# Attention weights scaled before their transposes, a deeper pipeline over head pairs, and the LSTM's h turned by plain matmuls

**Profile.** How to read it: one execution, slowest core, us unless ns; L and a number is a source line. 1 busy time by engine, 2 the same in 40 slices (tenths; PEclk the granted TensorE clock), 3 DMA queues, 4 the chain that set the end, 5 groups by cost and what they waited for, 6 DMA issues and landing times.

```text
span 3353.4 us, 59279 instructions
## 1 busy us (share of the span) xinstructions
PE 3116.5 (93%) x22704; PEld 1671.3 (50%) x22704; DVE 1838.7 (55%) x2669; ACT 1427.5 (43%) x2752; POOL 312.7 (9%) x841
## 2 busy tenths in 40 slices
PE   8539999999998999999999999999999998999996
PEld 4225653333795553333696553333497563333396
DVE  3675764444366774444356774444455775444445
ACT  2636542222466552222356653222356653222354
POOL 0010001111100001111100001111200000111100
PEclk9759999999998999999999999999999999999998
DMA  3001000000001001000001001000001000000000
GB/s 142 0 7 51 3 30 14 0 0 0 1 1 58 3 2 42 0 0 0 0 1 57 2 3 42 0 0 0 0 1 58 2 2 25 0 0 0 0 1 20
DMA packets 6881, 47.49 MB, mean 14 GB/s; under 512 B 672, under 2 KB 1320, under 8 KB 5032
## 3 DMA queue, kind: packets, MB, share of 16 engines
q1 hardware_dynamic: 6696, 44.85, 3.4%
HBM read 43.24 MB, written 1.61 MB: 13 GB/s over the span
## 4 chain that ended last, share of the span: by engine, by line
PE 86%; DVE 7%; ACT 5%; issue 1%; DMA 0%; POOL 0%; SPq 0%; POOLq 0%; DVEq 0%; ACTq 0%
PE ps L385 80%; PE ps L571 4%; DVE memory L724 2%; PE ps L653 2%; DVE memory L878 1%; DVE memory L729 1%; ACT memory L1049 0%; ACT memory L1188 0%; ACT hidden L1121 0%; DVE memory L895 0%; DVE memory L891 0%; ACT L1043 0%; ACT memory L1043 0%; ACT memory L1144 0%; DMA mixed<-in_patches 0%
## 5 line engine op out<-in xcount | busy, mean ns | idle before, releaser
L385 PE MATMUL ps<-lstm_sb,hidden 128*64 128x512 f32 x6272 | 1389.1, 595 | 6.7 <-POOL hidden L1320 6.7
L385 PEld LDWEIGHTS ps<-lstm_sb,hidden 128*64 128x64 f32 x6272 | 433.0, 136 | 824.9 <-issue 750.2
L1210 ACT ACTIVATE hidden<-ps 128x512 f32<-128x512 f32 x196 | 117.0, 597 | 729.6 <-PE ps L385 729.6
L936 DVE TENSOR_TENSOR cell<-cell,hidden 128x256 f32<-128x256 f32 x196 | 83.3, 425 | 342.7 <-ACT hidden L1210 342.7
L878 DVE RECIPROCAL memory<-ps 128x196 f32<-128x196 f32 x128 | 176.9, 1382 | 149.6 <-PE ps L385 148.8
L924 DVE COPY ps<-bias 128x1024 f32<-128x1024 f32 x200 | 243.1, 1217 | 0.0
L385 PE MATMUL ps<-lstm_sb_rounded,hidden_rounded 128*128 128x392 f32 x768 | 230.1, 348 | 2.2 <-ACT memory L1043 2.2
L385 PE MATMUL ps<-hidden,enc_sb 128*128 128x392 f32 x512 | 200.6, 520 | 15.9 <-ACT vbd L1167 12.8
L938 DVE TENSOR_TENSOR hidden<-hidden 128x256 f32<-128x256 f32 x196 | 83.3, 425 | 211.1 <-ACT hidden L1212 211.1
L385 PE MATMUL ps<-mixed_rounded,hidden_rounded 128*128 128x392 f32 x576 | 176.5, 372 | 22.7 <-DVE memory_rounded L976 17.9
L1314 POOL COPY memory<-hidden 128x128 f32 (+1 forms) x196 | 80.8, 412 | 1210.3 <-DVE hidden L949 1210.3
(11 more groups left out here) (254 smaller groups left out, 4409.6 us busy)
## 6 DMA issues: line engine op xcount, KB each, us to landing
lstm_sb<-in_lstmw SPq DMA_DIRECT2D x4, 4096.0 KB, 12.8
dec_sb<-in_decw SPq DMA_DIRECT2D x4, 1926.5 KB, 7.0
memory<-in_patches SPq DMA_DIRECT2D x4, 1568.0 KB, 14.9
enc_sb<-in_encw SPq DMA_DIRECT2D x4, 1416.0 KB, 10.8
mixed<-in_patches SPq DMA_DIRECT2D x4, 784.0 KB, 16.0
bias<-in_lstmb SPq DMA_DIRECT2D x4, 512.0 KB, 13.5
out<-acc SPq DMA_DIRECT2D x1, 1568.0 KB, 5.1
lstm_sb<-in_tokw SPq DMA_DIRECT2D x1, 676.5 KB
```

The costliest lines, as they stand in the source:

```text
L385: return pe.matmul(o, l, r, start=start, stop=stop, **kw)
L936: V.tensor_tensor(cell[:, :], cell[:, :], gate[:, DF:2 * DF], ALU.mult).then_inc(c_new, 1)
L1210: A(gate[:, 0:2 * DF], ps[:, 2 * par, :], ACT.Sigmoid).then_inc(gates, 1)
```

**Timings so far.**

- time, three runs: 3353.91 us median (3353.11 to 3357.13)
- profiled execution: 3356.21 us, span 3353.4 us
- busy share of the span: PE 93%, DVE 55%, ACT 43%, POOL 9%
- attention stretch 360 to 400 us: PE busy 40.00 of 40.00 us, granted clock 1.00
- LSTM stretch 510 to 700 us: PE busy 190.00 of 190.00 us, granted clock 1.00
- starts of the maximum (L891) over five slots: 399.74, 404.91, 410.15, 415.35, 421.66 us
- mean of one maximum (L891, DVE, 128x784): 963 ns
- mean of one turned half copied out (L1175, ACT): 497 ns
- mean of one kept q projection (L1161, ACT): 577 ns
- POOL TENSOR_TENSOR 128x256 at 862.28 us (L1286): 0.72 us

**Reference program.**

```python
h = _ln(jax.nn.relu(x @ ew1 + eb1) @ ew2 + eb2, eg, ebeta)
q, k, v = jnp.split(h @ aiw + aib, 3, axis=-1)          # 64 images x 49 tokens x 256; NH = 16 heads of 16
attn = jax.nn.softmax(jnp.einsum('bhqd,bhkd->bhqk', q, k) * SCALE, axis=-1)
o = jnp.einsum('bhqk,bhkd->bhqd', attn, v)
h = o @ aow + aob
def step(carry, xt):                                     # one step of one direction
    h, c = carry
    i, f, g, o = jnp.split(xt @ Wi + h @ Wh + b, 4, axis=-1)
    c = jax.nn.sigmoid(f) * c + jax.nn.sigmoid(i) * jnp.tanh(g)
    h = jax.nn.sigmoid(o) * jnp.tanh(c)
    return ((h, c), h)
```

**Change tried.**

- ScalarE's exponential is now followed by a sum over the 49 keys and a reciprocal of 16 values on VectorE, and by a product of 128x784 on GpSimd, which scales the probabilities before they are turned. The eight matmuls against `onesbd` are gone, and so are the reciprocal of 128x196 and the product after the weighing; a copy of 128x196 takes their place.
- In slot u TensorE turns pair u-2 and weighs pair u-3 (`LAG = 2`), with three buffers of probabilities in place of two. `v` is projected in slot 2 and `o` in slot 3 of a chunk, where it was the other way round. The weighing stands before the second projection.
- ScalarE's order within a slot was: first half turned, first projection kept, second half turned, exponential, second projection kept. It is now: first half turned, exponential, first projection kept, second half turned, second projection kept.
- In the LSTM, h is turned by four plain matmuls with 64 columns of h each as weights and the identity as the moving side, in place of two transposes.

```diff
@@ -110,8 +110,8 @@
 ROUTE_STEPS = "logits bias max shift exp sum recip weight turned kept0 kept1"
 ENC_STEPS = "w1 relu w2 bias square var sqrt recip norm affine"
 
-PAIR_STEPS = "scores max shift exp turn0 turned0 turn1 turned1"
-SUM_STEPS = "pv recip norm"
+PAIR_STEPS = "scores max shift exp total recip scaled turn0 turned0 turn1 turned1"
+SUM_STEPS = "pv kept"
 
 
...
@@ -141,6 +141,9 @@
 V_PROJECTIONS = [x for x in PROJECTIONS if x[0] == "v"]
 V_KEPT = {x: n + 1 for n, x in enumerate(V_PROJECTIONS)}
 SCORE_SLOTS = PAIRS * NCH
+LAG = 2
+PROBS = LAG + 1
+SETS = 4
 
 
 def build(nc, patches, tokw, wembed, bcoord, bspin, rbias, consts, selw, encw, lstmw, lstmb, decw, out):
...
@@ -564,20 +567,23 @@
                     last.then_inc(st.sem, 1)
 
                 def turn_probs(u, half):
-                    st = pr[u % 2]
-                    pe.wait_ge(st.sem, st.after(half_slots, ("exp", "turned0")[half], u // 2))
+                    st = pr[u % SETS]
+                    if u and half == 0:
+                        before = pr[(u - 1) % SETS]
+                        pe.wait_ge(before.sem, before.after(part_slots, "turned1", (u - 1) // SETS))
+                    pe.wait_ge(st.sem, st.after(part_slots, ("scaled", "turned0")[half], u // SETS))
                     for i in range(4):
                         hp = 4 * half + i
                         last = pe.transpose(ps[:, 4, i * P:(i + 1) * P],
-                                            prob[u % 2][:, 2 * hp:2 * hp + 2, :].rearrange("p h t -> p (h t)"), ident)
+                                            prob[u % PROBS][:, 2 * hp:2 * hp + 2, :].rearrange("p h t -> p (h t)"), ident)
                     last.then_inc(st.sem, 1)
 
                 def weigh(u):
                     c, p, st = u // PAIRS, u % PAIRS, su[u % 2]
-                    pe.wait_ge(pr[u % 2].sem, pr[u % 2].after(half_slots, "turned1", u // 2))
+                    pe.wait_ge(pr[u % SETS].sem, pr[u % SETS].after(part_slots, "turned1", u // SETS))
                     if u:
                         before = su[(u - 1) % 2]
-                        pe.wait_ge(before.sem, before.after(half_slots, "norm", (u - 1) // 2))
+                        pe.wait_ge(before.sem, before.after(half_slots, "kept", (u - 1) // 2))
                     if p == 0:
                         pe.wait_ge(proj_kept, e * ALL_KEPT + KEPT["v", 1, c])
                         pe.wait_ge(v_kept, e * len(V_KEPT) + V_KEPT["v", 1, c])
@@ -585,11 +591,8 @@
                         for h in (0, 1):
                             for r in range(4):
                                 at = m * 2 * T + h * T
-                                mm(ps[32 * r:32 * r + 32, 5, at:at + T], vb[c % 2][:, 2 * p + h, 4 * m + r, :],
-                                   probT[u % 2][:, 2 * r + m, h * T:(h + 1) * T])
-                    for r in range(4):
-                        last = mm(ps[32 * r:32 * r + 32, 5, 4 * T:8 * T], const["onesbd"],
-                                  probT[u % 2][:, 2 * r:2 * r + 2, :])
+                                last = mm(ps[32 * r:32 * r + 32, 5, at:at + T], vb[c % 2][:, 2 * p + h, 4 * m + r, :],
+                                          probT[u % 2][:, 2 * r + m, h * T:(h + 1) * T])
                     last.then_inc(st.sem, 1)
 
                 pe.wait_ge(en[7].sem, en[7].after(e, "sqrt"))
...
@@ -599,20 +602,22 @@
                     pe.wait_ge(en[c].sem, en[c].after(e, "sqrt"))
                 for u in range(SCORE_SLOTS):
                     beside = slot_projections(u // PAIRS, u % PAIRS)
-                    if u:
-                        turn_probs(u - 1, 0)
+                    if u >= LAG:
+                        turn_probs(u - LAG, 0)
                     scores(u)
                     for x in beside[:1]:
                         project(*x)
-                    if u:
-                        turn_probs(u - 1, 1)
+                    if u >= LAG:
+                        turn_probs(u - LAG, 1)
+                    if u > LAG:
+                        weigh(u - LAG - 1)
                     for x in beside[1:]:
                         project(*x)
-                    if u:
-                        weigh(u - 1)
-                turn_probs(SCORE_SLOTS - 1, 0)
-                turn_probs(SCORE_SLOTS - 1, 1)
-                weigh(SCORE_SLOTS - 1)
+                weigh(SCORE_SLOTS - LAG - 1)
+                for u in range(SCORE_SLOTS - LAG, SCORE_SLOTS):
+                    turn_probs(u, 0)
+                    turn_probs(u, 1)
+                    weigh(u)
 
                 for b in range(4):
                     last = mm(ps[:, b, :], avg_bf[:, 0:P], avg_bf.unsqueeze(1).broadcast_to([P, 2, 2 * P]))
@@ -650,7 +655,9 @@
                     def turn_h():
                         pe.wait_ge(h_new, e * T + t + 1)
                         for k in (0, 1):
-                            turned = pe.transpose(ps[:, 4, k * P:(k + 1) * P], hstep[:, k * P:(k + 1) * P], ident)
+                            for h in (0, 1):
+                                at = k * P + 64 * h
+                                turned = mm(ps[64 * h:64 * h + 64, 4, k * P:(k + 1) * P], hstep[:, at:at + 64], ident)
                         turned.then_inc(h_turned, 1)
 
                     if last_step:
...
@@ -865,35 +872,36 @@
                     normalise(c)
 
 
-                half_slots = e * (SCORE_SLOTS // 2)
+                half_slots, part_slots = e * (SCORE_SLOTS // 2), e * (SCORE_SLOTS // SETS)
 
                 def v_keep(m, c):
 
                     dve.wait_ge(proj_run, e * len(PROJECTIONS) + (AT["v", m, c] + 1))
                     v_places(c, m, 0, V.tensor_copy).then_inc(v_kept, 1)
 
-                def finish_pair(u):
+                def keep_pair(u):
                     c, p, st = u // PAIRS, u % PAIRS, su[u % 2]
                     dve.wait_ge(st.sem, st.after(half_slots, "pv", u // 2))
-                    V.reciprocal(rec[u % 2], ps[:, 5, 4 * T:8 * T]).then_inc(st.sem, 1)
-                    dve.wait_ge(st.sem, st.after(half_slots, "recip", u // 2))
                     o = ot[c % 2].rearrange("p (m n) -> p m n", m=2)[:, :, 2 * p * T:2 * (p + 1) * T]
-                    V.tensor_tensor(o, ps[:, 5, 0:4 * T].rearrange("p (m n) -> p m n", m=2),
-                                    rec[u % 2].rearrange("p (m n) -> p m n", m=2), ALU.mult).then_inc(st.sem, 1)
+                    V.tensor_copy(o, ps[:, 5, 0:4 * T].rearrange("p (m n) -> p m n", m=2)).then_inc(st.sem, 1)
 
                 def slot(u):
-                    st = pr[u % 2]
+                    st = pr[u % SETS]
                     beside = [x[1:] for x in slot_projections(u // PAIRS, u % PAIRS) if x[0] == "v"]
-                    if u >= 2:
-                        finish_pair(u - 2)
                     mx4 = mx[u % 2].rearrange("p (r g) -> p r g", r=4)
-                    dve.wait_ge(st.sem, st.after(half_slots, "scores", u // 2))
+                    dve.wait_ge(st.sem, st.after(part_slots, "scores", u // SETS))
                     V.tensor_reduce(mx4, scores4(), AX.X, ALU.max).then_inc(st.sem, 1)
+                    dve.wait_ge(st.sem, st.after(part_slots, "max", u // SETS))
+                    V.tensor_tensor(prob[u % PROBS][:, :, 0:T].rearrange("p (r g) t -> p r g t", r=4), scores4(),
+                                    mx4.unsqueeze(3).broadcast_to([P, 4, 4, T]), ALU.subtract).then_inc(st.sem, 1)
                     for x in beside[:1]:
                         v_keep(*x)
-                    dve.wait_ge(st.sem, st.after(half_slots, "max", u // 2))
-                    V.tensor_tensor(prob[u % 2][:, :, 0:T].rearrange("p (r g) t -> p r g t", r=4), scores4(),
-                                    mx4.unsqueeze(3).broadcast_to([P, 4, 4, T]), ALU.subtract).then_inc(st.sem, 1)
+                    dve.wait_ge(st.sem, st.after(part_slots, "exp", u // SETS))
+                    V.tensor_reduce(tot[u % 2], prob[u % PROBS][:, :, 0:T], AX.X, ALU.add).then_inc(st.sem, 1)
+                    dve.wait_ge(st.sem, st.after(part_slots, "total", u // SETS))
+                    V.reciprocal(tot[u % 2], tot[u % 2]).then_inc(st.sem, 1)
+                    if u > LAG:
+                        keep_pair(u - LAG - 1)
                     for x in beside[1:]:
                         v_keep(*x)
 
...
@@ -1170,22 +1178,22 @@
                     last.then_inc(proj_kept, 1)
 
                 def turned(u, half):
-                    st = pr[u % 2]
-                    act.wait_ge(st.sem, st.after(half_slots, ("turn0", "turn1")[half], u // 2))
+                    st = pr[u % SETS]
+                    act.wait_ge(st.sem, st.after(part_slots, ("turn0", "turn1")[half], u // SETS))
                     A(probT[u % 2][:, 4 * half:4 * half + 4, :].rearrange("p h (b t) -> p (h b) t", t=T),
                       ps[:, 4, :].rearrange("p (hb t) -> p hb t", t=TP)[:, :, 0:T], ACT.Copy).then_inc(st.sem, 1)
 
                 def slot(u):
```

(63 more changed lines are left out.)

**Estimate beforehand.** It took TensorE to bound attention and LSTM, but expected ScalarE's new order to limit most attention slots. 3354 - 10 (steady slots) + 4 (drain) + 20 (LSTM) = 3368, shaded to 3364 us, range 3328 to 3390.

**Effect.** Run time went down by 0.55%.

| | before | after |
|---|---|---|
| time | 3353.91 us median (3353.11 to 3358.62, five runs) | 3337.74 us median (3332.47 to 3340.07, five runs) |
| ratio to before | | 0.9945, 95% interval 0.9931 to 0.996 |
| span of the profiled execution | 3353.4 us | 3335.7 us |
| starts of the maximum, one after another, in a steady chunk | 5.17, 5.24, 5.20, 6.31 us: 21.92 | 5.08, 5.81, 5.95, 5.08 us: 21.92 |
| step of the LSTM | 7.39 us | 7.35 us |

What follows compares the result with a forecast made beforehand.

Steps and rivals of the forecast that it cites:

- the cost of the two transposes of h: LSTM: the two transposes were taken to delay the input product by 0.37 us in each step.
- Its reading of what limits the attention's slots: Attention: a loop through ScalarE's new order sets slots, about 5.05 us for q and o, 5.75 for k; v on TensorE, 5.85.
- its size of the plain turn: LSTM: eight plain matmuls of a quarter of the columns take at least 0.45 us in all, likelier 0.48.
- the 20 us lost: LSTM: the plain turn adds some 0.1 us to each of 196 steps on TensorE's path, 20 us.
- the forecast's own sum: Whole kernel: 3354 - 10 + 4 + 20 = 3368 us, shaded down to 3364.
- what the removed matmuls are worth: Attention: the ones matmuls hold TensorE 0.44 us a slot, 56 us over 128 slots if TensorE stayed the limit.
- 10 us from the steady slots: Attention: a chunk falls from 21.9 to about 21.7 us, 10 us gained over 32 chunks.
- 4 for the drain: Attention's end: one more pair turned alone and GpSimd's product, some 2 us, give back about 4 us over four experts.
- The strongest way to the other side: Whole kernel: h costs no more, TensorE limits most slots, 45 us or more come back: about 3308 us; no separate chance.

**Why the prediction was wrong.**

I forecast 3364 us, a slower kernel; it took 3338. The step that failed is the cost of the two transposes of h, which it put at 0.37 us and which is 0.52 us; that turned the sign. Its reading of what limits the attention's slots held, and so did its size of the plain turn.

**The main cause of the gain: h turned by plain matmuls is cheaper, not dearer.** The forecast said that eight plain matmuls would take at least 0.45 us against 0.37 for the two transposes, so 0.1 us more in each of 196 steps, 20 us. The new side was sized right: the plain turn holds TensorE for 0.48 us. The old side was mis-sized. The 0.37 us was read from the start of the first transpose to the start of the next wide matmul. Those are not the ends of what the transposes cost: the first one also starts 0.53 us behind the last pair of wide matmuls, where pairs follow each other at 0.43, and the pair behind the transposes is itself followed 0.48 us later. The transposes cost 0.10 + 0.37 + 0.05 = 0.52 us a step; the plain form costs 0.48 and neither of the two edges. A step fell from 7.39 to 7.35 us, 7.6 us over the kernel, and h turned plainly in the old kernel, with nothing else changed, took 3344.1 us, 11 us less (ratio 0.9967, 0.9955 to 0.9979). With the transposes put back into the new kernel the time rose to 3346.83 us and the steps to 7.39 us. The step period held the right number all along: 7.39 us less 16 pitches of 0.43 us (6.9 us) leaves about 0.5. With the 7.6 us gained in place of the 20 us lost the forecast's own sum would have given 3354 - 10 + 4 - 7.6 = 3340 us, and the kernel took 3338.

Of the 11 us that the plain turn gave by itself only 7.6 are seen in the steps. The remainder is within the interval (7 to 15 us). The trace of the old kernel with h turned plainly is 9.1 us shorter than that of the old kernel: 7.6 in the LSTM, 1.6 in the encoders, decoders and the rest, whose code is the same.

A transpose takes the whole array (its rows say 128\*128), while the LSTM's matmuls run in pairs on 64 columns each (128\*64); the plain turn keeps that shape, and its first matmul starts with no delay (0.43 us behind the last pair). That the edges come from the change of shape fits the rows, and a like amount is seen in the attention: the weighing, on 32 columns, is followed after 0.38 us by matmuls of its shape and after 0.49 us by those of 128 columns. It was not separated from two rivals. One is the kind of the instruction. The other is the load of the weights: VectorE has h ready 0.36 us behind the last pair in both kernels, so neither form can load its weights earlier, and a transpose starts 0.17 us behind h and the plain matmul, which loads half as many columns, 0.07 us. A run with the same turn on data that is ready long before would tell. The Trainium skill ("TensorEngine Tiling (Array Packing)", Restrictions) says that column tiling, where a matmul takes a part of the array's columns, disables the transpose mode for fp32 input. By that rule the transposes could not be had in the 64-column shape, so the plain form is the one that fits between such matmuls; no run here tried the mode on 64 columns.

**Right: taking eight matmuls off TensorE gives nothing in the steady attention, because ScalarE's order closes a loop.** The forecast said that the slots would be set by scores, maximum, shift, exponential, kept projection, second half copied out and transposes, at 5.05 us for q and o and 5.75 for k, with 5.85 for v. Measured were 5.08, 5.81, 5.08 and 5.95. A chunk (four slots) took 21.92 us before and 21.92 after; forecast was 21.7. (From 21.92 to 21.7 is 7 us over 32 chunks, and not the 10 that the forecast's sum had.) With the copy of the second half moved ahead of the kept projection the k slot fell from 5.81 to 4.92 us, a chunk to 20.69 and the kernel to 3320.57 us. With the removed matmuls made again, into memory that nobody reads, the k slot did not move at all (5.81 us), q and o grew by 0.17 us and v by 0.32, and the kernel took 3360.97 us, 23 us more and not 56. So TensorE was idle for part of these slots, and the order of ScalarE was the limit.

**Mis-sized there: what the removed matmuls are worth.** The forecast took 0.44 us a slot, from the start of the ones matmuls to the start of what followed. In the v slots, where TensorE has no wait, making them again cost 0.32 us. The 0.44 held a hand-over that stays: the weighing is followed by its neighbour after 0.38 us if that has its own shape (the ones, also 32 columns wide) and after 0.49 us if it is the 128-column projection or a transpose. TensorE's rows with and without them give 0.34 us (0.83 less 0.49). Their full worth over 128 slots is 43 us, not 56.

**The attention's small gain (8 us, ratio 0.9977 with only that part of the change) lies outside the steady slots.** The forecast for this part was 6 us, from other terms (10 us from the steady slots, less 4 for the drain), so that the size nearly fits is luck. The first slots got shorter: the first five maxima start 18.3 us apart from first to last and not 21.9, since the first two slots have no transposes (before, only the first); that is 3.6 us an expert, which the forecast did not have. The drain got longer: from the last maximum to the LSTM 22.4 us and not 19.6, where the forecast had 1 us an expert. In the fourth expert, the only one with a high clock at its end in both kernels, that leaves 0.4 us (187.27 against 186.89 us). The rest goes with TensorE's clock. The windows before, over the last three slots and the drain of the first, third and fourth expert (columns: stretch, length, busy time of PE, PEld, DVE, ACT and POOL with instructions, granted clock, DMA share, GB/s):

```profile
465.50:502.54 37.04, 29.14 (x377) 15.24 (x378) 19.01 (x24) 11.97 (x19) 1.44 (x4) 0.82 0.17 59
...
2008.50:2045.44 36.94, 29.05 (x377) 15.21 (x378) 19.02 (x24) 11.97 (x19) 1.44 (x4) 0.82 0.17 62
2780.09:2813.88 33.79, 25.13 (x377) 12.91 (x378) 19.01 (x23) 11.97 (x19) 1.44 (x4) 0.95 0.18 61
```

The code of the four experts is the same, and one of them is 3.2 us shorter, at a mean granted clock of 0.95 and not 0.82. After, the third and fourth had 0.91 there, and the third expert's attention, at 0.82 before, got 3.4 us shorter. Nothing in the change aims at that, and no run separated it from the rest of the attention's gain. With h alone turned plainly in the old kernel, the attention's code unchanged, the four stretches add up to 758.6 us against 758.4, but all four take 189.4 to 190.4 us and the short one is gone. Behind the LSTM the same is seen: in the first 16 us the clock was 0.68 to 0.69 in all four experts before and 0.79 in three of four after, and 3.7 us of the gain lie in the encoders, decoders and the rest. Why the clock falls earlier or later there was not settled: the run with ScalarE's order changed fell to 0.72, the next one, with the weighing moved as well, was back at about 0.9.

**The strongest way to the other side, as I wrote it,** asked for both: a plain turn that costs nothing more, and TensorE left as the limit, for 3308 us. The first half came true, the second only once ScalarE's order was changed too: with both, and the weighing behind the second projection, the kernel took 3305.48 us. That it comes so near to 3308 is partly luck: the turn gained something where this way had it at nothing, the removed matmuls are worth 43 us at most, and the clock at the end of the attention moves the time by 10 us and more.

**What to carry to other kernels.**

What an operation in the middle of a full stream costs is not its own start-to-start time: take the period of the loop, and subtract the pitch of everything else that is in it. Between matmuls that run on parts of the array, turning a small tile with plain matmuls of the same shape can beat the transpose: here by 0.04 us a step, with eight instructions in place of two. And before work is taken off the busiest engine, follow the loop from one slot to the next through the other engines in their new order: one kept projection ahead of a copy held 1.23 us a chunk, nearly the 1.36 us that the removed matmuls are worth there.

**What the runs showed of the hardware.**

- What follows a group on TensorE sets a part of its time, in a stream without gaps, from the start of the group to the start of the next: the weighing (32 columns) took 0.38 us ahead of matmuls of 32 columns and 0.49 us ahead of 128-column ones; four transposes took 0.43 to 0.44 us ahead of a 128-column projection, 0.53 us ahead of the small matmuls of the scores or the weighing, and 0.58 to 0.59 us ahead of these when they themselves stood behind the weighing or a 64-column projection.
- Two stretches with equal instructions differed by 6 us in 37 (412 matmuls in 26.90 us at a mean granted clock of 0.91, in 33.28 us at 0.72). Of 24.9 us that one edit gained up to the last maximum, 10.9 us were lost between there and the LSTM in the profiled execution.
- GpSimd's product of 128x784 with a broadcast operand took 1.52 us, less than the 2 us or so that I had worked out from its 128x256 row, and a maximum that VectorE took beside it (397.61 us, during a product from 396.88 to 398.40) lasted 0.97 us, as before the change.
